# Two-layer model with experts: another handover from the experts to layer one, and places of their own for two batches

### What is the reference?

```python
output = zeros.at[flat_idx].add(contrib)              # experts, layer zero
x = x + gb * where(assigned, output / gate_sums, output)
h = layernorm(x) * (1 + ca) + sa                       # layer one
avg = cumsum(h, axis=1) / arange(1, l + 1)
pc = avg_by_head @ W_pe + b_pe                         # 2 * 31 per head
w = softmax(stt + sigmoid(gate) * dyn)                 # 31 taps of each token and head, causal
out = sum(w[..., kk] * padded[:, kk:kk + l] for kk in range(31))
v = layernorm(out @ W_fc.T + h) * gamma + beta
x = x + ga * v
h = layernorm(x) * (1 + cb) + sb
x = x + gb * (relu(h @ W1 + b1) @ W2 + b2)
```

### Which lines change?

GpSimd no longer drains and signals at the second meeting, so the others wait for four signals there; in exchange every engine waits for the last additions. SyncE issues the loads of batch zero's `x2` halves, of the row and of the weights ahead of the meeting, and those of the `moe` halves as soon as the additions have landed. The tiles they go to lie at other addresses, and in the experts' stage the `work` and `probs` tiles lie behind `hidden`. In the last block of the experts the products of chunks 0 and 1 with the last four slices stand ahead of those of chunks 2 and 3. The first half of batch zero goes through share, join and add in two pieces of two chunks. Batches 0 and 1 have tables of places of their own (`STARTS_D`), and the loads of the bands are steps of their own (`load_band`); from batch 2 on the table is as it was, and a band's load stands where it stood.

```diff
     def meet(self, e, n):
         e.drain().then_inc(self.stage_end, 1)
-        e.wait_ge(self.stage_end, 5 * n)
+        self.join_stage(e, n)
+
+    def join_stage(self, e, n):
+        e.wait_ge(self.stage_end, 5 if n == 1 else 5 * n - 1)
         self.free = Banks()
...
+def additions_done(K, t, e):
     for n in range(2):
-        e.wait_ge(s(f"added{n}"), 64 * (t.NI // 2))
+        e.wait_ge(K.sem(f"added{n}"), 64 * (t.NI // 2))
...
+            if i < t.NI - 1 or f < KF - 4:
...
+            else:
+                if f == KF - 2:
+                    part(KF - 4, (2, 3))
+                part(f, (0, 1)).then_inc(s("y_part"), 1)
+                if f == KF - 1:
+                    part(KF - 3, (2, 3))
+                    part(KF - 2, (2, 3))
+                    part(KF - 1, (2, 3)).then_inc(s("y_part"), 1)
...
+STARTS_D = [({"l1_split": 0.77, "l1_low": 1.2, "l1_contract": 2.59, "share": (1.97, 7.06), "load": (-3.75, 4.31), "join": (3.02, 11.27),
+      "add_in": (5.33, 12.27), "stats_in": (7.08, 12.94), "root_in": (5.08, 14.01), "norm_in": (7.96, 15.38), "load_bias_row": 2.75,
...
+      "load_band": (13.73, 15.18, 16.82, 18.13, 19.59, 21.03, 22.49, 24.06, 25.59, 26.83, 29.5), "load_gain_row": 15.42,
...
+            ({"l1_split": 0.6, "l1_low": 1.03, "l1_contract": 2.59, "share": (2.72, 10.03), "load": (-0.28, 8.31), "join": (4.65, 11.88),
...
+def layer_one_early_sync(K, t2, t, e):
+    s, A, D, H, HC = K.sem, K.A, K.D, K.HEADS, t.HC
+    e.wait_ge(*K.setup("vector", "token_share"))
+    e.dma_start(t.row_in[:, :], K.row1_dram[0:1, 0:D].to_broadcast([P, D])).then_inc(s("row_in"), 16)
+    for half in range(2):
+        e.dma_start(t.x2[half][:, :, :], by_batch(K, t, K.x1_dram)[0][:, half * HC:(half + 1) * HC, :]).then_inc(s(f"l1_x{half}"), 16)
...
+    for dst, src in loads:
+        e.dma_start(dst, src).then_inc(s("d_weights"), 16)
+    additions_done(K, t2, e)
+    for half in range(2):
+        e.dma_start(t.moe[half][:, :, :], by_batch(K, t, K.moe_dram)[0][:, half * HC:(half + 1) * HC, :]).then_inc(s(f"l1_moe{half}"), 16)
...
+def pieces_of(n, HC):
+    return [slice(0, HC)] if n else [slice(0, HC // 2), slice(HC // 2, HC)]
...
-        elif name == "first_bands" and b == 0:
-            e.wait_ge(*K.setup("pool", "bands"))
-            load_band(0)
-            load_band(1)
-        elif name == "convolve":
-            load_band(b * NT + args[0] + 2)
+        elif name == "load_band":
+            load_band(b * NT + args[0])
...
             expert_tensor(K, t2, e)
+            additions_done(K, t2, e)
             K.meet(e, 2)
...
             expert_pool(K, t2, e)
-            K.meet(e, 2)
+            additions_done(K, t2, e)
+            K.join_stage(e, 2)
...
             expert_sync(K, t2, e)
+            layer_one_early_sync(K, t2, t3, e)
             K.meet(e, 2)
```

More of the change, by code:

```diff
@@ L352, with evenly, timed_banks @@
 SLICES = 4
-def timed_banks(count, steps, slices, wanted, of, paired=()):
+def evenly(count, steps, slices):
+    return [(place + slices * i, name, i, *args) for place, name, _, *args in steps for i in range(count)]
+def timed_banks(steps, wanted, of, paired=()):
     free, at = {bank: 0.0 for bank in of}, {}
-    for place, name, i, *args in sorted((place + slices * i, name, i, *args) for place, name, _, *args in steps for i in range(count)):
+    for place, name, i, *args in sorted(steps):
         number, hold = wanted.get(name, (0, 0))
@@ L398, in retention_tiles @@
     placed = order_b(KF)
-    t.steps, t.bank = [step for _, *step in placed], timed_banks(t.N, placed, KF, BANKS_B, range(6))
+    t.steps, t.bank = [step for _, *step in placed], timed_banks(evenly(t.N, placed, KF), BANKS_B, range(6))
     return t
@@ L964, in expert_tiles @@
     second = [K.split_tile(ctx, "fc1", [P, KD, F]), K.split_tile(ctx, "fc2", [P, KF, D])]
-    t.f1, t.f2, t.f3 = (K.tile(ctx, f"work{n}_", [P, W]) for n in range(1, 4))
-    t.probs = K.tile(ctx, "probs", [P, W])
-    t.below, t.less = t.f1[:, 0:P], t.f1[:, P:2 * P]
     with ExitStack() as routing:
@@ L975, in expert_tiles @@
     t.hidden = K.split_tile(ctx, "hidden", [P, SLICES, HT])
+    t.f1, t.f2, t.f3 = (K.tile(ctx, f"work{n}_", [P, W]) for n in range(1, 4))
+    t.probs = K.tile(ctx, "probs", [P, W])
+    t.below, t.less = t.f1[:, 0:P], t.f1[:, P:2 * P]
     t.w1, t.w2 = zip(first, second)
@@ L1588, in expert_tensor, with part @@
                 pe.wait_ge(s("fc2_low"), 2 * (x + 1))
[L1589 to L1596, removed]
+            def part(f, chunks):
+                for ch in chunks:
+                    first = f == 0 and ch % 2 == 0
+                    if first:
+                        take(6 + ch // 2, *K.later("y_full", 2 * i + ch // 2 + 1))
+                    for j, (y, w) in enumerate(t.hidden[:, (KF * i + f) % SLICES, ch * P:(ch + 1) * P].pairs(t.w2[x % 2][:, f, :])):
+                        p = pe.matmul(y_chunk(K, ch), y, w, start=first and j == 0, stop=f == KF - 1 and j == 2 and ch % 2 == 1)
+                return p
+            if i < t.NI - 1 or f < KF - 4:
+                if f == KF - 1:
+                    part(f, (0, 1)).then_inc(s("y_part"), 1)
+                    part(f, (2, 3)).then_inc(s("y_part"), 1)
+                else:
+                    part(f, range(C)).then_inc(s("y_part"), 1)
+            else:
+                if f == KF - 2:
+                    part(KF - 4, (2, 3))
+                part(f, (0, 1)).then_inc(s("y_part"), 1)
+                if f == KF - 1:
+                    part(KF - 3, (2, 3))
+                    part(KF - 2, (2, 3))
+                    part(KF - 1, (2, 3)).then_inc(s("y_part"), 1)
 PLACES_D = {
@@ L1606 @@
     "energies": (11.61, 13.56, 15.61, 17.61, 19.47, 21.61, 23.61, 24.94), "exponentials": (11.89, 13.82, 15.85, 17.92, 19.85, 21.85, 23.85, 25.7),
-    "softmax": (12.2, 14.2, 16.2, 18.2, 20.07, 22.2, 24.06, 26.2), "first_bands": 15.8, "load_gain_row": 17.78,
+    "softmax": (12.2, 14.2, 16.2, 18.2, 20.07, 22.2, 24.06, 26.2), "load_band": (13.73, 15.18, 16.82, 18.13, 19.59, 21.03, 22.48, 23.93, 25.38, 26.83, 28.28), "load_gain_row": 17.78,
     "window_turn": (15.95, 17.4, 18.85, 20.3, 21.75, 23.2, 24.65, 26.1, 27.55, 29.12, 30.45),
@@ L1623 @@
 }
-def order_d(KF):
+STARTS_D = [({"l1_split": 0.77, "l1_low": 1.2, "l1_contract": 2.59, "share": (1.97, 7.06), "load": (-3.75, 4.31), "join": (3.02, 11.27),
+      "add_in": (5.33, 12.27), "stats_in": (7.08, 12.94), "root_in": (5.08, 14.01), "norm_in": (7.96, 15.38), "load_bias_row": 2.75,
+      "turn_in": (8.13, 16.28), "average": (10.09, 10.27, 17.53, 17.74), "add_row": (11.44, 19.25),
+      "kernel_product": (10.4, 12.37, 14.85, 15.73, 18.38, 20.38, 22.79, 24.8),
+      "gated": (10.32, 12.5, 14.55, 15.06, 18.34, 20.32, 22.74, 24.74),
+      "energies": (11.18, 13.56, 15.61, 17.61, 19.05, 21.62, 23.74, 24.94),
+      "exponentials": (11.46, 13.82, 15.85, 17.92, 19.43, 21.86, 23.98, 25.9),
+      "softmax": (11.77, 14.2, 16.2, 18.19, 19.65, 22.21, 24.19, 26.2),
+      "load_band": (13.73, 15.18, 16.82, 18.13, 19.59, 21.03, 22.49, 24.06, 25.59, 26.83, 29.5), "load_gain_row": 15.42,
+      "window_turn": (16.03, 17.48, 18.55, 20.38, 21.83, 22.68, 24.73, 26.48, 27.63, 29.2, 30.53),
+      "convolve": (16.81, 18.12, 19.58, 21.02, 23.82, 23.92, 25.37, 27.58, 28.27, 29.72, 31.17),
+      "mix": (19.08, 20.42, 21.92, 24.82, 26.22, 27.72, 31.24, 31.45),
+      "center_mid": (19.04, 20.44, 21.94, 24.84, 26.79, 27.74, 30.64, 32.04), "root_mid": (25.32, 31.92), "residual_mid": (25.65, 32.85),
+      "stats_x3": (26.41, 34.51), "root_x3": (26.09, 34.38), "norm_x3": (27.46, 35.68), "turn_mid": (29.71, 36.63),
+      "load_out_row": 33.95, "gain_out": (42.75, 50.91), "result": (45.34, 54.63)},
+     33.2),
+            ({"l1_split": 0.6, "l1_low": 1.03, "l1_contract": 2.59, "share": (2.72, 10.03), "load": (-0.28, 8.31), "join": (4.65, 11.88),
+      "add_in": (5.29, 12.04), "stats_in": (6.3, 13.26), "root_in": (7.29, 15.43), "norm_in": (7.83, 15.71), "load_bias_row": 5.68,
+      "turn_in": (8.99, 17.62), "average": (9.97, 10.15, 17.37, 18.15), "add_row": (11.83, 19.83),
+      "kernel_product": (10.79, 12.87, 14.85, 16.8, 18.79, 20.8, 22.79, 24.8),
+      "gated": (10.57, 12.58, 14.39, 16.58, 18.59, 20.58, 22.58, 24.58),
+      "energies": (11.6, 13.56, 15.61, 17.61, 19.46, 21.61, 23.61, 24.94),
+      "exponentials": (11.88, 13.82, 15.85, 17.92, 19.84, 22.01, 23.85, 25.62),
+      "softmax": (11.76, 14.2, 16.2, 18.2, 20.06, 22.2, 24.06, 26.2),
+      "load_band": (14.3, 15.75, 17.39, 18.7, 20.16, 21.6, 23.05, 24.5, 25.95, 27.4, 28.46), "load_gain_row": 19.3,
+      "window_turn": (15.95, 17.4, 18.85, 20.3, 21.75, 23.2, 24.65, 26.1, 27.55, 29.12, 30.45),
+      "convolve": (16.82, 18.13, 19.59, 21.03, 22.48, 23.93, 25.38, 26.83, 28.23, 29.73, 31.18),
+      "mix": (19.06, 20.4, 21.9, 24.8, 26.2, 27.7, 30.6, 31.43), "center_mid": (18.97, 20.37, 21.87, 24.77, 26.18, 27.67, 30.57, 31.97),
```

(91 more changed lines are left out.)

### What did one profiled run look like?

One profiled execution on the slowest core, in us unless ns is written; L12 is line 12 of the kernel. 1 busy time (PEld: TensorE's weight loads), 2 busy tenths in 40 slices (PEclk: granted clock), 3 DMA queues, 4 the chain that ended last, 5 costly groups with the idle time before them and its releaser, 6 DMA issues.

```text
span 3489.0 us, 67464 instructions
## 1 busy us (share of the span) xinstructions
PE 3309.7 (95%) x25168; PEld 2788.8 (80%) x25168; DVE 2647.2 (76%) x6171; ACT 2074.5 (59%) x4055; POOL 1257.8 (36%) x1072
## 2 busy tenths in 40 slices
PE   6999999999996999999999369999999999999999
PEld 4888888888885789999999347888888888888888
DVE  5888888888877865555554378888888888888884
ACT  4667776777665555555665245555555555555554
POOL 1333333332331266656655332332333323223320
PEclk8999999999998999999999689999999999999999
DMA  5322332222212354444443365666656566666651
GB/s 179 101 94 94 114 107 99 71 80 80 74 35 89 74 121 105 94 106 107 106 96 61 91 122 121 128 124 128 126 120 123 125 128 129 124 128 127 129 102 41
DMA packets 746020, 366.38 MB, mean 105 GB/s; under 512 B 551278, under 2 KB 696246, under 8 KB 745558
## 3 DMA queue, kind: packets, MB, share of 16 engines
q1 hardware_dynamic: 717278, 319.57, 37.1%
q0 software_dynamic: 28416, 42.49, 6.7%
HBM read 224.93 MB, written 135.99 MB: 103 GB/s over the span
## 4 chain that ended last, share of the span: by engine, by line
PE 80%; DVE 9%; ACT 3%; issue 2%; DMA 2%; POOL 2%; SPq 1%; POOLq 0%; another core or an unknown queue 0%; ACTq 0%; DVEq 0%
PE bank L1594 10%; PE bank L1580 10%; PE bank L2201 10%; PE bank L2215 10%; PE bank L841 9%; PE bank L821 9%; PE bank L2172 6%; PE bank L130 5%; PE bank L2151 3%; PE bank L2183 2%; PE bank L798 2%; DVE x L723 2%; DVE stats L634 1%; PE bank L2146 1%; ACT sides L1124 1%
## 5 line engine op out<-in xcount | busy, mean ns | idle before, releaser
L1476 DVE TENSOR_TENSOR hidden_low<-bank,hidden_high 128x512 fp32r<-128x512 f32 x256 | 176.0, 688 | 243.7 <-ACT hidden_high L1177 157.8
L841 PE MATMUL bank<-w_high,gT_low 128*128 128x256 f32 x1024 | 314.7, 307 | 1.9 <-DVE gT_low L713 1.8
L1170 ACT ACTIVATE bank<-bank,fc_bias 128x512 f32<-128x512 f32 x256 | 169.7, 663 | 245.1 <-PE bank L1580 231.3
L597 ACT ACTIVATE bank<-bank,b 128x512 f32<-128x512 f32 x256 | 168.6, 659 | 242.5 <-PE bank L821 239.4
L1962 ACT ACTIVATE bank<-bank,l_b 128x512 f32<-128x512 f32 x256 | 168.9, 660 | 241.0 <-PE bank L2201 240.5
L2215 PE MATMUL bank<-l_w_high,l_hidden_low 128*128 128x256 f32 x1024 | 302.9, 296 | 0.0
L2172 PE MATMUL bank<-bandT,window 128*32 128x96 f32 x5632 | 270.6, 344 | 27.8 <-DMA bandT<-bands 22.5
L841 PE MATMUL bank<-w_low,gT_high 128*128 128x256 f32 x1024 | 289.6, 283 | 0.0
L841 PE MATMUL bank<-w_high,gT_high 128*128 128x256 f32 x1024 | 289.5, 283 | 0.0
L2215 PE MATMUL bank<-l_w_high,l_hidden_high 128*128 128x256 f32 x1024 | 285.7, 279 | 0.0
L2215 PE MATMUL bank<-l_w_low,l_hidden_high 128*128 128x256 f32 x1024 | 285.7, 279 | 0.0
(11 more groups left out here) (365 smaller groups left out, 10737.8 us busy)
## 6 DMA issues: line engine op xcount, KB each, us to landing
bandT<-bands SPq DMA_DIRECT2D x352, 240.0 KB, 3.6
fc_full<-in_L_ffn_fc_wT SPq DMA_DIRECT2D x32, 1024.0 KB
bands<-zeros SPq DMA_DIRECT2D x22, 768.0 KB, 7.5
x<-in_L_attn_x SPq DMA_DIRECT2D x32, 512.0 KB, 6.0
moe_output<-zeros SPq DMA_DIRECT2D x32, 512.0 KB, 6.3
x_after_retention<-x SPq DMA_DIRECT2D x32, 512.0 KB, 3.0
moe_input_and_gates<-xn SPq DMA_DIRECT2D x32, 512.0 KB, 4.6
x<-x_after_retention SPq DMA_DIRECT2D x32, 512.0 KB, 5.8
```

The source lines that it names most:

```text
L841: m = pe.matmul(out, x, w, start=False, stop=f == KF - 1 and j == 2 and c % 2 == 1)
L1170: e.activation(bank[:, :], bank[:, :], ACT.Gelu, bias=t.b1[:, x, f:f + 1]).then_inc(s("hidden_full"), 1)
L1476: v.tensor_tensor(t.hidden.low[:, n % SLICES, :], K.banks[t.bank["expand", i, f, 0]][:, :], t.hidden.high[:, n % SLICES, :], ALU.subtract) ...
```

### How fast was the old version?

| what | before |
|---|---|
| time, median of three runs | 3490.91 us (3490.0 to 3492.52) |
| profiled execution's own time | 3490.79 us |
| its span in the profile | 3489.0 us |
| TensorE busy | 3309.7 us (95%) |
| VectorE busy | 2647.2 us (76%) |
| ScalarE busy | 2074.5 us (59%) |
| GpSimd busy | 1257.8 us (36%) |
| TensorE busy, 1900 to 2020 us | 57.95 of 120 us, granted clock 0.74 |
| TensorE busy, 1940 to 1970 us | 0 |
| TensorE busy, 2020 to 2100 us | about 54 of 80 us |
| TensorE busy, 2420 to 2600 us | 178.75 of 180 us, granted clock 1.00 |

### What did the forecast say?

TensorE was taken to bound the kernel almost everywhere, busy in 95% of the span, except at the handover from experts to layer one. From 3491, minus 11 (handover) and 10 (ramp), gave 3470 us; 3453 to 3484 in 8 of 10 cases.

### What happened to the run time?

The edit hardly moved the run time (-0.38%).

The changed kernel takes 3480.05 us (median of six runs, 3473.3 to 3480.68) beside 3492.2 us of the kernel before in runs on the same chips (3490.0 to 3492.52). The difference of the medians is 12.2 us. The ratio, estimated from all the runs and not from the two medians alone, is 0.9962, 95% interval 0.9951 to 0.9973: 0.4% faster, between about 9 and 17 us.

The account below looks back on a forecast made before the run.

Parts of the forecast that it names:

- The path: Whole span: TensorE is saturated from about 2100 us on, so bringing that point forward shortens the span one for one.
- The handover's sum: Serial chain from the experts to layer one: earlier loads, no GpSimd drain, split additions and earlier scatters together save about 11 us.
- The drain of 4.47 us and the issue behind it: Handover: GpSimd's 4.47 us drain and about 0.8 us of SyncE issue go, as GpSimd no longer drains.
- The load: Handover: the 6.77 us load of the expert sums falls to 4 us with other loads sent earlier, minus 2.8.
- Two pieces for share, join and add: Handover, first half of batch zero: 1.71 + 2.35 + 1.24 us in series become about 3.9, minus 1.4.
- Finishing chunks 0 and 1 ahead: Last expert block: finishing these chunks ahead of 18 matmuls lets the four scatters start some 1.5 us sooner.
- 10 us from the ramp: Layer one's start: earlier gain row and separate band loads cut waits of 21.9 and 5.1 us; 10 us, least certain.
- The other side: Batches zero and one: new order delays batch zero's chain, in-order engines lose more than 11 us, 3495 us; slower 0.03.

### Why was the prediction right on the direction and wrong on the ramp?

**The path.** It said that TensorE is saturated from about 2100 us on, so that whatever brings this point forward shortens the span one for one. That held: the change brought the first step of layer one's norm on VectorE forward by 9.8 us, counted from a late step of the experts that the change doesn't touch, and where the last batch's output row is loaded, more than 1,400 us later, the lead was 12.8 us. Taking 4.5 us of it away again at the start, by issuing the loads late, cost 3.9 us at the same late point. The measured 12.2 us (3492.2 to 3480.05, ratio 0.9962) lie in the predicted range of 3453 to 3484 us, but the likeliest value, 3470, promised 21: the handover delivered 9.8 of its 11 us, and of the other 10 us at most 3 came.

**The main cause.** It is the shorter handover from the experts to layer one, and in it above all the early loads. With batches 0 and 1 back at the places that all batches share, the kernel still took 3481.76 us beside 3491.93, 10.2 us faster. With GpSimd's drain put back and the loads early, layer one began 9.1 us sooner than in the kernel before. With the drain gone and the loads put back behind the meeting it began only 5.3 us sooner, and the kernel took 3485.2 us beside 3491.93 (ratio 0.9980): the load of the expert sums took 7.35 us again in place of 3.80, and was issued 1 us later.

**The handover's sum.** It was predicted at 11 us and measured at 9.8. The last two of its terms were read in traces only; no run took them back alone.
- The drain of 4.47 us and the issue behind it were to give 5.3 us; that stretch shrank from 5.44 to 0.07 us, 5.4 less. But the reason given, that GpSimd no longer drains, isn't what the new kernel lives on: with the drain back and the loads early, the kernel took 3479.74 us, and layer one began 0.7 us later than without the drain. The load of 3.80 us fits beside the drain of 4.47, so once the load is early the drain costs almost nothing. The two savings don't add.
- The load was to shrink by 2.8 us; from issue to use it took 3.89 us in place of 6.85, 3.0 less.
- Two pieces for share, join and add were to give 1.4 us; they gave 0.78. The sum took a half add for half a whole one. Beside GpSimd's second join the first piece of VectorE's add took 1.64 us, and the second, alone, 0.68; the undivided add takes 1.22.
- Finishing chunks 0 and 1 ahead was to start the scatters (the indirect transfers that add the results in DRAM) 1.5 us sooner; they started 0.6 us sooner. The new order asks for the last hidden slice earlier, so TensorE stood waiting 0.56 us for it, and chunks 2 and 3 ended 0.8 us later.

**The step that failed: 10 us from the ramp.** The ramp is the stretch from layer one's first matmul until TensorE is saturated near 2100 us. The term was drawn from two waits, 21.9 us of TensorE for the first bands and 5.1 us of VectorE for the gain row, and from VectorE being busy only three quarters of the ramp. The changed places left the first wait, for all bands up to 2110 us, at 21.2 and the second at 5.9 us. The wait for batch 0's gain row did vanish, but batch 1's row, now placed at 19.3 instead of 17.78, stood in SyncE's queue behind a write and a load of bands and cost VectorE 5.9 us in one wait.

In all the ramp gave 3.0 us in the two traces (12.8 less 9.8), and even these can't be put down to the places: with the common places it gave 2.4 us, with the first two bands loaded together as before 3.2, with the drain put back 3.3, with the loads behind the meeting 3.6. All stand against the same single trace of the kernel before, in which batch 0's gain row took 8.67 us to land beside 5.43 us at the same order of steps. Whether that is an effect of the change or chance in that one trace is open. By the medians the common places cost 1.7 us, less than the intervals resolve.

The reading of waits as gain was itself the error. With the common places TensorE waited 5.9 us for bands, with the common places and the first two bands loaded together 18.2 us, and the kernels took 3481.76 us beside 3491.93 and 3480.93 beside 3489.86: these 12 us of TensorE's wait were slack. VectorE seems to have had slack as well: 16 row maxima less, about 10 us of its work, brought 2 us in the trace. Something was gained when the cause of a wait was cut: with the softmax weights of batches 0 and 1 written to another place, so that the loads of their bands no longer waited for them (the convolution of these two batches then lacks them), the last batch came 5.6 us earlier than in the changed kernel. Its four runs, 3473.55 to 3477.34 us, lie below all runs on the same chip of the kernels with the common places and with the drain back. So part of the ramp hangs on the way of the weights through DRAM. That the rest is a chain from VectorE over SyncE's queue to the bands and back is a reading of the traces, which no run has shown.

**The other side.** A loss by in-order engines in the new order of batches 0 and 1, with 3495 us as its time (a price that no row backed), did not come; in the traces the new order was 0.5 us ahead of the common places at the last batch.

### What carries over to other kernels?

At a meeting of all engines, first issue what the next stage needs first, as soon as its own inputs have landed, and send everything else ahead of it: here that took a load from 6.8 to 3.8 us and hid all but 0.7 us of a drain of 4.5 us that had looked like a saving of its own. Two remedies against the same stretch are priced by the longer of the branches that remain, not by their sum. And in a ramp, where several engines are each idle for a quarter of the time or more, a long wait of the engine that will later be the bottleneck need not say what ending it brings: here 12 us of it brought nothing. Follow the chain, or cut the cause once and measure. One trace of the kernel before is a thin base for gains of 3 us; take several before reading such a gain as real.

### What did the runs show of the hardware?

An add of VectorE took longer beside GpSimd's work on SBUF, and GpSimd was not slowed itself. The trace of the changed kernel has VectorE's two halves of one add, of equal size, so (min, median and max ns of the two, first and last start):

```profile
L2098 DVE TENSOR_TENSOR x<-x,moe x2: 679/1159/1639, 1958.6 to 1960.2; 128x512 f32<-128x512 f32 x2
```

and GpSimd's two halves of the join:

```profile
L1932 POOL TENSOR_TENSOR moe<-moe,row_in x2: 1262/1263/1264, 1957.2 to 1958.5; 128x512 f32<-128x512 f32 x2
```

VectorE's first half began while GpSimd's second, begun at 1958.5, was under way, and took 0.96 us longer than the other; GpSimd's two took the same. The kernel with the common places has 1.64 and 0.68 us again. The Trainium skill, SBUF — State Buffer, section Who interferes with whom, says that a VectorE instruction with two SBUF inputs contends with a GpSimd instruction that reads SBUF, and that the one that comes second waits for the first. By that rule the first half waits for GpSimd's second join; the trace agrees, with 1.64 us against 0.68.

GpSimd's drain behind four indirect transfers took 4.47 us, in the kernel before and with the drain put back, though the last addition had landed 0.1 us before it began. With the expert sums loaded beside it, layer one began 0.7 us later than without the drain.
